# A graph network's edge stage: tiles in ordered pairs, one query product per tile, and four tiles' sums in one PSUM block

**Profiler page.** How to read it: one execution, slowest core, us unless ns; L and a number is a source line. 1 busy time by engine, 2 the same in 40 slices (tenths; PEclk the granted TensorE clock), 3 DMA queues, 4 the chain that set the end, 5 groups by cost and what they waited for, 6 DMA issues and landing times. The chain is left out here.

```text
span 3153.5 us, 62642 instructions
## 1 busy us (share of the span) xinstructions
PE 2533.9 (80%) x18415; PEld 1855.2 (59%) x18415; DVE 2309.6 (73%) x4036; ACT 1277.3 (41%) x2919; POOL 1467.8 (47%) x1363
## 2 busy tenths in 40 slices
PE   0896999999999999999453899678999999967058
PEld 0453555555655555555443555468988898966035
DVE  8554888888888888888463776687999899937601
ACT  0342555555555555555110111175545444533011
POOL 4686777777777777775343080251000000034251
PEclk9996999999999999999775999888999999988579
DMA  6327999999999999997223432100000000011050
GB/s 156 70 83 212 263 271 258 270 268 262 263 268 265 269 266 266 263 268 211 48 78 97 125 116 73 50 22 14 12 10 12 10 11 10 11 49 50 24 138 24
DMA packets 252155, 428.59 MB, mean 136 GB/s; under 512 B 58711, under 2 KB 162496, under 8 KB 251875
## 3 DMA queue, kind: packets, MB, share of 16 engines
q0 software_dynamic: 91920, 235.61, 27.6%
q1 hardware_dynamic: 156736, 185.86, 20.7%
q10 hardware_dynamic: 3344, 5.11, 0.5%
HBM read 508.04 MB, written 155.53 MB: 210 GB/s over the span
## 5 line engine op out<-in xcount | busy, mean ns | idle before, releaser
L1111 POOL DMA_INDIRECT edge_kv<-scratch_kv,edge_idx x784 | 890.7, 1136 | 302.5 <-issue 188.4
L1455 PE MATMUL edge_ps_o<-edge_vals,edge_onehot 128*128 128x264 f32 x1568 | 438.8, 402 | 25.1 <-ACT edge_rows L1320 16.4
L2893 PE MATMUL msg_ps_o<-all_fp,msg_at 125*123 125x256 bf16 x3375 | 436.4, 278 | 19.3 <-ACT msg_at L2946 15.7
L1320 ACT ACTIVATE edge_rows<-edge_ps_o 128x264 f32<-128x264 f32 x784 | 292.2, 392 | 291.0 <-PE edge_ps_o L1455 278.3
L1136 DVE TENSOR_TENSOR edge_prod<-edge_ps_q,edge_kv 128x512 f32<-128x512 f32 x392 | 257.5, 687 | 194.3 <-PE edge_ps_q L1370 179.5
L2893 PEld LDWEIGHTS msg_ps_o<-all_fp,msg_at 125*123 125x123 bf16 x3375 | 373.0, 138 | 25.6 <-ACT msg_at L2946 18.7
L1455 PEld LDWEIGHTS edge_ps_o<-edge_vals,edge_onehot 128*128 128x128 f32 x1568 | 258.8, 189 | 188.7 <-ACT edge_rows L1320 136.5
L1245 ACT ACTIVATE edge_hid<-edge_ps_h,edge_b 128x512 f32<-128x512 f32 x392 | 247.9, 685 | 179.8 <-PE edge_ps_h L1339 179.8
L1370 PE MATMUL edge_ps_q<-edge_qw,edge_slots 128*128 128x256 bf16 x2352 | 294.9, 276 | 27.0 <-DMA edge_qw<-scratch_qc 26.3
L2918 POOL TENSOR_TENSOR msg_x<-msg_x,msg_b 125x256 f32<-125x256 f32 x25 | 30.1, 1202 | 614.2 <-PE msg_ps_n L2869 614.2
L1370 PEld LDWEIGHTS edge_ps_q<-edge_qw,edge_slots 128*128 128x128 bf16 x2352 | 217.0, 99 | 137.6 <-issue 101.5
(11 more groups left out here) (525 smaller groups left out, 4278.4 us busy)
## 6 DMA issues: line engine op xcount, KB each, us to landing
edge_qw<-scratch_qc SPq DMA_DIRECT2D x980, 192.0 KB
scratch_part<-edge_rows SPq DMA_DIRECT2D x196, 396.0 KB
scratch_part<-edge_rows SPq DMA_DIRECT2D x196, 132.0 KB
edge_ef<-in_edge_t_dram SPq DMA_DIRECT2D x98, 256.0 KB
edge_sgb<-scratch_seg SPq DMA_DIRECT2D x98, 256.0 KB, 6.6
ffn_w<-in_L_ffn_w_dram SPq DMA_DIRECT2D x18, 1024.0 KB
edge_kv<-scratch_kv,edge_idx POOLq DMA_INDIRECT x784, 5.2
scratch_kv<-tab_kvrow SPq DMA_DIRECT2D x25, 250.0 KB
```

Of the source, the lines that this page charges most:

```text
L1111: pool.indirect_dma_start(kv[p][:, t, :], None, K.kv_d, bass.IndirectOffsetOnAxis(ap=idx[p][:, t:t + 1], axis=0)).then_inc(rows_in[p][q], 16)
L1320: act.activation(rows[q % 2][:, t, :], ps_o[t % 2][:, 0:RW], ACT.Copy).then_inc(row_ready, 1)
L1455: pe.matmul(ps_o[t % 2][:, 0:RW], onehot[q % 2][:, t, :], vals[q % 2][:, t, :], start=True, stop=True).then_inc(out_done, 1)
L2893: m = pe.matmul(ps_o[gl % 3][0:GR, 0:D], at[gl % 3][:, h, :], K.fp[:, h, k, :], start=h == 0 and k == 0, stop=h == NT - 1 and k == 2)
```

**Timings so far.**

| What | Value |
|---|---|
| Time, median of 3 runs | 3154.52 us (3152.68 to 3162.14) |
| The profiled execution: its time, its span | 3155.3 us, 3153.5 us |
| Granted TensorE clock, mean | 0.921 |
| TensorE, VectorE, GpSimd, ScalarE busy, whole span | 80%, 73%, 47%, 41% |
| From 600 to 900 us, inside the edge loop: TensorE, VectorE, GpSimd, ScalarE busy | 277.47, 254.96, 224.35, 169.52 us of 300 |
| The same stretch: granted clock, DMA engines' share, rate | 1.00, 0.95, 266 GB/s |
| Last tile of the edge loop | about 1508 us |
| Granted clock from 1508 to 1560 us (join), TensorE busy 15.73 of 52 us | 0.58 |

**Computes.**

```python
Q = (h @ Wq).reshape(n, H, HD); K = (h @ Wk)...; V = (h @ Wv)...      # 8 heads of 32
score = einsum('ehd,ehd->eh', Q[dst], K[src]) / sqrt(HD)
score = score + relu(efeat @ W1 + b1) @ W2 + b2
m = segment_max(score, dst); ex = exp(score - m[dst])
denom = segment_sum(ex, dst); alpha = ex / denom[dst]
out = segment_sum(alpha[:, :, None] * V[src], dst).reshape(n, D) @ Wo + bo
```

**Change tried.** The preparation forms pairs of neighbouring tiles and calls a pair narrow if its destinations span at most 32 rows. It orders the pairs so that all wide ones come first, writes the tiles' records (segments, mask of starts, rank, source indices) through DRAM into that order with eight indirect transfers, reads them back, and turns them. The first 14 groups (room for 112 wide pairs, the most there can be) keep the code for both kinds; the other 35 have code for narrow pairs alone. There, a query window is laid over 96 partitions (32 rows x 3 bf16 parts), so one product of 96 rows per tile takes the place of three. `onehot` is 32 columns wide, and the sums of four tiles go into four blocks of 32 partitions of one PSUM tile, which ScalarE copies in one piece and one transfer stores. Edge features are read pair by pair, in 512-byte pieces where they were 2 KB. The gathers wait for other signals. The maxima of the tiles are stored group by group, and the join gathers them and the tiles' first rows with fourteen indirect transfers where it had plain ones. All through the kernel, indirect transfers of 125 rows now have 128, with rows at the end whose index points past the end, or nowhere in use.

```diff
+def two_kinds(eng, turn):
+    last = (EG - 1) // 2
+    edge = WG // 2
+    def static(g):
+        return g >= WG
+    turn(0, static)
+    with eng.Fori(1, edge - 1) as it:
+        turn(it, lambda g: False)
+    turn(edge - 1, static)
+    turn(edge, static)
+    with eng.Fori(edge + 1, last - 1) as it:
+        turn(it, lambda g: True)
+    turn(last - 1, static)
+    turn(last, static)
+def stored(n, narrow=True):
+    return 16 * n + 16 * (WG * NQ // 2) if narrow else 32 * n
+def loaded(n, narrow):
+    wide = WG * NQ // 2
+    return 32 * n + 64 * wide if narrow else 96 * n
...
# edge_attention, transfers
-                at = ranks(X, 0, QT)
-                sp.dma_start(qw[0:QS, s], K.qc_d[bass.ds(at[0], QS), :].unsqueeze(1).to_broadcast([QS, QT, 3 * D]),
-                             cond=at[1] >= NARROW).then_inc(qw_in[s], 16)
-                for t in range(QT):
-                    sp.dma_start(qw[:, s, t, :], K.qc_d[bass.ds(at[t], P), :], cond=at[1] < NARROW).then_inc(qw_in[s], 16)
+                a = values(0, X * 2, 2, QR - P)
+                if narrow:
+                    for v in range(2):
+                        sp.dma_start(qw[0:KS, s, v, 0:D], K.qc_d[bass.ds(a[v], QS), :].rearrange("r (k d) -> (r k) d", k=3)
+                                     ).then_inc(qw_in[s], 16)
+                    return
...
-                sp.dma_start(ef[h][:], I["edge_t"][bass.ds(G, 1), :, h * 4 * EW:(h + 1) * 4 * EW].rearrange(
-                    "o p (b e) -> (o p) b e", b=4)).then_inc(ef_in[h], 16)
+                for b in range(4):
+                    pair = values(3, G * PG + 2 * b + h, 1, NPAIR - 1)[0]
+                    sp.dma_start(ef[h][:, b, :], I["edge_t"][bass.ds(pair, 1)].rearrange("o p e -> (o p) e")
+                                 ).then_inc(ef_in[h], 16)
...
+                np = KS if narrow else P
+                sp.dma_start(sgb[h][0:np], K.segp_d[bass.ds((2 * G + h) * w, w)].unsqueeze(0).to_broadcast([np, w])
...
+                if narrow:
+                    sp.dma_start(K.part_d[bass.ds(Q * P + WROWS, P), :], rows[b][:, 0, :].bitcast(I32)).then_inc(rows_out[b], 16)
+                    return
...
# gathers
-                        paced = ((vals_ready, W + 1), (out_done, QT * W + 2),
-                                 (out_done, QT * W + 4), (q_done, 2 * (W + AHEAD + 1) + 1))
+                        paced = ((vals_ready, W + 1), (out_done, QT * (W + 1)),
+                                 (q_done, 2 * (W + AHEAD + 1) + 1), (q_done, 2 * (W + AHEAD + 1) + 2))
...
# VectorE
+                        np = QS if narrow(G) else P
...
-                        dve.tensor_tensor(onehot[q % 2][:], K.col[:].unsqueeze(1).to_broadcast([EW, QT, P]),
+                        dve.tensor_tensor(onehot[q % 2][:, :, 0:np], K.col[:, 0:np].unsqueeze(1).to_broadcast([EW, QT, np]),
...
# ScalarE
+                        if narrow(G):
+                            act.wait_ge(out_done, (Q + 1) * QT)
+                            act.activation(rows[q % 2][:, 0, :], ps_o[q % 2][:, 0:RW], ACT.Copy).then_inc(row_ready, QT)
...
# TensorE, queries and sums
+                        if narrow:
+                            m = pe.matmul(ps_q[h][:, (t % 2) * D:(t % 2 + 1) * D], slots[s % 2][0:KS, t * EW:(t + 1) * EW],
+                                          qw[0:KS, s % NW, h, 0:D], start=True, stop=True)
+                            continue
                         for k in range(3):
                             m = pe.matmul(ps_q[h][:, (t % 2) * D:(t % 2 + 1) * D], slots[s % 2][:, t * EW:(t + 1) * EW],
                                           qw[:, s % NW, t, k * D:(k + 1) * D], start=k == 0, stop=k == 2)
...
+                        if narrow(G):
+                            first = isinstance(Q, int) and Q == FIRST_Q
+                            pe.wait_ge(row_ready, QT * Q if first else QT * (Q - 1))
+                            for t in range(QT):
+                                m = pe.matmul(ps_o[q % 2][t * QS:(t + 1) * QS, 0:RW], onehot[q % 2][:, t, 0:QS], vals[q % 2][:, t, :],
+                                              start=True, stop=True, skip_group_check=True)
+                            m.then_inc(out_done, QT)
...
# prepare
+            for k in range(PK):
+                pool.indirect_dma_start(K.rec_d, bass.IndirectOffsetOnAxis(ap=pos_i[:, k:k + 1], axis=0), rec[:, k, :], None,
+                                        bounds_check=ET - 1, oob_is_err=False).then_inc(rec_out, 16)
...
+            sp.dma_start(byp[:], K.rec_d.rearrange("(p k) j -> p k j", p=PP)).then_inc(byp_in, 16)
...
# join_attention
-            sp.dma_start(edge0[:].bitcast(I32), K.part_d.rearrange("(p k j) f -> p k j f", p=EP, j=EW)[:, :, 0, :]).then_inc(rows_in, 16)
+            for k in range(EK):
+                pool.indirect_dma_start(mxg[:, k].rearrange("p h c -> p (h c)"), None, K.mx_d,
+                                        bass.IndirectOffsetOnAxis(ap=K.pos_t[:, k:k + 1], axis=0)).then_inc(mx_in, 16)
...
+            for k in range(EK):
+                pool.indirect_dma_start(edge0[:, k, :].bitcast(I32), None, K.part_d,
+                                        bass.IndirectOffsetOnAxis(ap=K.rb_t[:, k:k + 1], axis=0)).then_inc(rows_in, 16)
...
# one of the transfers that go from 125 rows to 128
-                pool.indirect_dma_start(K.tbuf_d, bass.IndirectOffsetOnAxis(ap=place[:, i:i + 1], axis=0), xall[:, i, :], None,
+                pool.indirect_dma_start(K.tbuf_d, bass.IndirectOffsetOnAxis(ap=place[:, i:i + 1], axis=0), xall_p[:, i, :], None,
                                         bounds_check=TOPK - 1, oob_is_err=False).then_inc(placed, 16)
```

More of the change, by code:

```diff
@@ L44 @@
 QR = 26 * P
-NARROW = QR - P
-TW = EW + 2
+NPAIR = ET // 2
+PG = GT // 2
+WP = 112
+WG = 2 * WP // GT
+WROWS = 2 * WP * (P - QS)
+PR = WROWS + ET * QS
+TW = EW + 3
+REC = 2 * EW + EW + 1 + 4
 FAR = 1.0e6
@@ L139, in prepare @@
         run = sb("run", [PP, 2, PK])
+        away2 = sb("away2", [PP, PK // 2])
+        span = sb("span", [PP, PK // 2])
+        near = sb("near", [PP, PK // 2])
+        wrun = sb("wrun", [PP, PK // 2])
+        wide = sb("wide", [PP, PK // 2])
+        before = sb("before", [PP, PK // 2])
+        after = sb("after", [PP, PK // 2])
+        pix_i = sb("pix_i", [PP, PK // 2], I32)
+        pix = sb("pix", [PP, PK // 2])
+        pos = sb("pos", [PP, PK])
+        pos_i = sb("pos_i", [PP, PK], I32)
+        rb = sb("rb", [PP, PK])
+        rb_i = sb("rb_i", [PP, PK], I32)
+        byp = sb("byp", [PP, PK, REC])
+        srcp = sb("srcp", [PP, PK, EW])
+        segp = sb("segp", [PP, W], BF16)
+        crow_s = sb("crow_s", [PP, 4, PK // 2], I32)
+        src_n = sb("src_n", [EW, ET], I32)
+        third_r = sb("third_r", [P, 1])
         third = sb("third", [PP, PK])
@@ L172, in prepare @@
         psT = [ps(f"psT{i}") for i in range(2)]
+        psR = [ps(f"psR{i}") for i in range(2)]
         psL = [ps(f"psL{i}") for i in range(2)]
@@ L301, in _ @@
             then(dve.tensor_tensor_scan(run[:, 0, :], new[:], new[:], 0.0, ALU.add, ALU.max))
-            then(dve.tensor_scalar(third[:], third[:], -MAGIC, None, ALU.add))
-            then(dve.tensor_tensor_scan(run[:, 1, :], third[:], third[:], 0.0, ALU.add, ALU.max))
-            assert n == RUN, n
+            v2 = "p (v t) -> p v t"
+            run_v, count_v = run[:, 0, :].rearrange(v2, t=2), count[:].rearrange(v2, t=2)
+            also(dve.tensor_scalar(third[:], third[:], -MAGIC, None, ALU.add))
@@ new lines, in _ @@
+            then(dve.tensor_tensor(away2[:], run_v[:, :, 1], run_v[:, :, 0], ALU.subtract))
+            also(dve.tensor_tensor_scan(run[:, 1, :], third[:], third[:], 0.0, ALU.add, ALU.max))
+            then(dve.tensor_tensor(span[:], away2[:], count_v[:, :, 0], ALU.add))
+            also(dve.tensor_scalar(near[:], span[:], float(QS), None, ALU.is_le))
+            then(dve.tensor_scalar(wide[:], span[:], float(QS), None, ALU.is_gt))
+            also(dve.tensor_tensor(away2[:], span[:], count_v[:, :, 1], ALU.subtract))
@@ new lines, in _ @@
+            then(dve.tensor_tensor_scan(wrun[:], wide[:], wide[:], 0.0, ALU.add, ALU.max))
+            assert n == WIDES, n
+            sv2 = rec[:, :, SPREAD_AT].rearrange(v2, t=2)
+            also(dve.memset(sv2[:, :, 0], 0.0))
+            also(dve.tensor_tensor(sv2[:, :, 1], away2[:], near[:], ALU.mult))
+            also(dve.tensor_copy(rec[:, :, WIDE_AT].rearrange(v2, t=2), wide[:].unsqueeze(2).to_broadcast([PP, PK // 2, 2])))
+            dve.wait_ge(made, 6)
+            also(dve.tensor_copy(rec[:, :, PAIR_AT].rearrange(v2, t=2), pix_i[:].unsqueeze(2).to_broadcast([PP, PK // 2, 2])))
@@ L310, in _ @@
+            also(dve.scalar_tensor_tensor(out=row0[:], in0=run[:, 1, :], scalar=base[:, 1:2], in1=third[:],
+                                          op0=ALU.add, op1=ALU.subtract))
+            then(dve.scalar_tensor_tensor(out=before[:], in0=wrun[:], scalar=base[:, 2:3], in1=wide[:],
```

(49 more changed lines are left out.)

369 lines of the change are left out of this document (221 added, 148 removed).

**Estimate beforehand.** Edge-stage transfers were to set the narrow quartets' period, with TensorE's work falling too. From 3154 us, 77 off for narrow quartets, 25 off for 128-row transfers, 12 added for preparation and join: 3064 us, between 3005 and 3110.

**Effect.** The edit cost 2.0% of the run time.

The kernel became slower: 3218.72 us (3214.84 to 3222.61, 8 runs) against 3157.03 us (3150.63 to 3162.14, 8 runs) beside it, a ratio of 1.0196 with a 95% interval of 1.0184 to 1.0208. The profiled execution took 3219.57 us, its span is 3217.8 us.

The account below looks back on a forecast made before the run.

Parts of the forecast that it names:

- the 56 wide quartets stay as they are: Edge loop, groups with code for both kinds: no change in time per quartet, so nothing in the forecast sum.
- The narrow quartets: 5.7 us, 77 us saved: Edge loop, 35 narrow groups: transfers decide, a quartet falls from 6.25 to 5.7 us, 140 x 0.55 = 77 us saved.
- the forecast 4.8 us: Narrow quartets: VectorE needs about 4.8 us a quartet, with a one-hot tile a quarter as wide.
- TensorE was to need 3.2 us: Narrow quartets: query products 0.99 us less and sums 1.5 us less leave TensorE some 3.2 us a quartet.
- Sums of four tiles at 0.7 us: Narrow quartets, TensorE: products into 32-column blocks overlap, so sums fall from 2.24 to 0.7 us a quartet.
- The feared way to the slower side: small pieces, a low clock, preparation and join: Whole kernel: period stays at 6.3 us, preparation and join cost 30 us more: 3175 us; slower by over 0.3% 0.06.
- Outside the loop: 25 us saved by transfers of 128 rows, 12 us lost: Some 100 indirect transfers save 0.25 us each; reordering and turns add about 8 us, fourteen gathers before the join about 4.

**Why the prediction was wrong.**

The kernel was to fall from 3154 to 3064 us and rose to 3218.7 us. The main cause lies in the first 56 quartets of the edge loop, the 14 groups whose code still serves narrow and wide pairs. They took 8.8 us each where they had taken 6.2, 140 us more in all, because SyncE, which starts every plain transfer of the loop in order, had become the limit. Per quartet its time rose from 4.96 to 9.30 us in the middle of that part, which is the whole period there: half a group's features, one issue of 0.38 us before, became four loads of a pair's number into a register and four transfers, some 4 us; and a query window needs six numbers from three register calls (a gap of 2.2 us where one call for four took 0.8) and six transfers in the place of five. Some 0.3 us of the rise are gaps at the turns of SyncE's loop, 3.9 to 5.0 us where they were 0.7, in which VectorE's scan, for which the next transfer has to wait, had long ended. While SyncE works through this, the next window isn't requested; TensorE waits for the window, VectorE and GpSimd for TensorE, and the DMA engines stand at 0.68 busy and 180 GB/s where they had 0.94 and 265.

The runs show it from both sides. With one plain transfer for the features, at the same 512-byte pieces, the kernel took 3108.5 us, 110 us less. With the six numbers fetched in one call and all transfers kept it took 3197.6 us, and with both 3088.1 us, 2.2% faster than the kernel before (ratio 0.9782, 0.9765 to 0.9799). And the kernel before, given nothing but the four register loads and four smaller transfers for each half group, went from about 3159 to 3395.3 us, a quartet from 6.2 to 7.4 us.

Point by point:

- **The failed step: "the 56 wide quartets stay as they are."** I compared the work of TensorE, VectorE and the bytes, which do stay, and didn't count SyncE's instructions, because a transfer queue appears in no row of busy time. The diff showed nearly all of it: `values` ahead of each feature transfer, four transfers in the place of one, three calls, six transfers with conditions. SyncE's timeline of the kernel before had the prices: an issue 0.33 to 0.38 us, a skipped one 0.1 us and a gap, a call for four values 0.8 us. From the 4.96 us of before, six more transfers and eight register calls a group, (6 x 0.35 + 8 x 0.8)/4 = 2.1 us a quartet, and two more calls for each window, 1.6 us, give 8.7 us, against a period of 6.2; the long turns of the loop were not to be read there. This step is some 150 us of the miss of 155: 140 store to store, and most of the 12 up to the first store, which runs under the same code (9.5 of them came back with the plain feature transfer).
- **The narrow quartets: 5.7 us, 77 us saved.** Measured 5.65 us and 69.5 us saved. The reason given fits as well: there the DMA engines stay at 0.94 busy and 264 GB/s, and the period goes with the bytes, 1.51 MB a quartet against 1.66; no run changed the bytes alone. VectorE needed the forecast 4.8 us. TensorE was to need 3.2 us and needed 4.4, at a granted clock of 0.81 where it had been 1.00: query products took 0.76 us a quartet and not 0.49, and the edge network's first product, which the change doesn't touch, 1.59 us where it took 1.13. That step was mis-sized, and it cost nothing as 4.4 is still under the period. The register loads for the features stand in this code too and cost nothing: a window takes one register call and two transfers here, and from 900 to 1300 us SyncE still waited 58 of 400 us for other engines. The saving is smaller than forecast as a quartet before took 6.15 us there and not 6.25.
- **Sums of four tiles at 0.7 us.** Measured 0.75 us a quartet against 2.24 before: eight products of 450 ns each run in 0.75 us, where eight of 402 ns had taken 2.24. That is what the Trainium skill says in "TensorEngine Tiling (Array Packing)", Theoretical Speedup: a dimension of 32 or less allows up to four tiles at a time, for a speedup of up to 4. The trace agrees, with a third of the time of before. What the shorter sums gave by themselves was not tried.
- **The feared way to the slower side: small pieces, a low clock, preparation and join.** It named a time on the right side (3175 us; its terms add up to 3171, or 3178 with the period at 6.3) with the wrong cause. The pieces of 512 bytes go at 264 GB/s in the narrow groups. TensorE's granted clock was indeed 0.81 there, between its two levels of 1.2 and 2.4 GHz, with TensorE busy 230 of 300 us, and the period still came down to 5.65 us. Preparation and the stages behind the loop cost nothing net.
- **Outside the loop: 25 us saved by transfers of 128 rows, 12 us lost.** Behind the loop the spans differ by 20.4 us in favour of the change, and the preparation lost 2.5 us where 8 were expected. That is 18 us gained where 13 were forecast. The 200 indirect transfers that went from 125 rows to 128 take 0.24 us less each on GpSimd (mean 1.25 before, 1.01 after).
- **The signals for the gathers** weren't in the sum; with the old ones the changed kernel took 3219.8 us, the same.

The Trainium skill, in "DMA: Bandwidth & Descriptors", Issuing engines are not separate DMA queues, says that the sequencer's time to initiate a transfer "is usually small relative to the DMA itself". In this loop it was not small: SyncE took 4.96 of 6.25 us even before the change, and after it 9.3 us of SyncE, register loads included, went with 1.66 MB that the DMA engines had carried in 6.2 us.

What stays open: the long gaps at the turns of SyncE's loop. They took some 15 of the 140 us in the first 56 quartets, and some 90 of the 237 us that the kernel before lost to the register loads and smaller transfers. From 400 to 650 us the queues that fetch instructions moved 18 to 20 packets in the kernels with these gaps, and none to four in those that run such a loop there without them; that the loop's code is fetched anew at the turn is likely by this, but no run took the gaps away alone. Register loads and transfers weren't told apart either, and what the skipped window transfers cost by themselves (about 1.5 us a quartet by the timeline, before and after) was not tried alone.

**What to carry to other kernels.**

Before a change that reorders data by numbers made at run time, write an account of the engine that issues the transfers, per turn of the loop: 0.33 us for each transfer, some 0.4 for one that its condition skips, 0.6 to 0.8 for each register call (1.1 to 1.9 for one of six values), and compare the sum with the period; this queue is in order, so a late item delays all behind it by its full length. When no engine is busy and the DMA engines aren't either, look at the issuing queue's timeline and at its waits: waits that vanish are the sign that it has become the limit. Look also at the gap where its loop turns, which can grow with the code in the loop. And code that handles a rare case for a fixed number of groups is paid in all of them: here 56 quartets paid for pairs of which the inputs had none, and with room for six such groups in place of fourteen the kernel took 3094.6 us.

**What the runs showed of the hardware.**

- A register load from SBUF on SyncE shows in the timeline as a gap only. Ahead of a transfer: one value 0.6 to 0.8 us, four values in one call 0.82 us, six in one call 1.1 to 1.9 us, six in three calls 1.8 to 2.9 us. The Trainium skill, in "DMA: Bandwidth & Descriptors", Latency and other measured facts, gives a floor of about 600 ns for a `tensor_load`; the gaps for one value agree, while the load's own record (`TENSOR_LOAD`) is shorter, with a median of 0.29 us in both kernels.
- A transfer skipped by its condition isn't free: 0.07 to 0.11 us of issuing and 0.3 us up to the next.
- Features in pieces of 512 bytes and in pieces of 2 KB went at nearly the same rate in this mix, 264 and 266 GB/s.
- Indirect transfers of 128 rows took GpSimd less time than those of 125: a mean of 1.01 against 1.25 us over 200 of them.
- The turn of SyncE's loop took 0.7 us from the item ahead to the next in the kernel before and 3.9 to 5.0 us in the changed one, with the code for both kinds. The queues that fetch instructions moved nothing from 400 to 650 us in the first and 18 packets in the second; that the one comes from the other is not shown.
